# A recommendation tower on one core: the interaction columns multiplied as three fp32r calls on high and low parts

## What was changed

The column weights and the turned columns are each held as a high part and a low part in fp32r. The weights of the columns are loaded and split in tile 0 through the same staging buffer as the others, as three more chunks. Each chunk of columns takes three fp32r calls in place of one fp32 call: high by high, high by low, then, behind a new semaphore, low by high. VectorE makes the low part of the columns. ScalarE takes the columns ahead of the split of group 5 instead of behind it. In tiles 0 to 14 the first two of the four products of group 3 move ahead of the turns of groups 4 and 5.

```diff
--- before.py
+++ after.py
@@ -74,7 +74,8 @@
         w_lo = sb("w_lo", [P, NF, H1], fp32r)
-        w_cols = sb("w_cols", [P, NCC, H1])
+        w_cols_hi = sb("w_cols_hi", [P, NCC, H1], fp32r)
+        w_cols_lo = sb("w_cols_lo", [P, NCC, H1], fp32r)
         w_2 = sb("w_2", [P, K2, H2])
@@ -85,7 +86,8 @@
         ctx_rows = sb("ctx_rows", [P, TILES, NCTX])
-        cols_t = sb("cols_t", [P, NCC * P])
+        cols_hi = sb("cols_hi", [P, NCC * P], fp32r)
+        cols_lo = sb("cols_lo", [P, NCC * P], fp32r)
         h1 = sb("h1", [P, H1])
@@ -142,6 +144,7 @@
         s_cols_out = sem("s_cols_out")
+        s_cols_lo = sem("s_cols_lo")
         s_acc = sem("s_acc")
@@ -227,18 +230,20 @@
+            for n in range(FULL):
+                load_weights(NF + n)
+            c = NF + FULL
+            sp.wait_ge(s_w_lo, c - STAGES + 1)
+            sp.dma_start(stage[0:REST - 1, c % STAGES, :], w_top1[c * P:K1, :]
+                         ).then_inc(s_w_raw[c % STAGES], 16)
+            sp.dma_start(stage[REST - 1:REST, c % STAGES, :],
+                         b_top1.rearrange("(o n) -> o n", o=1)).then_inc(s_w_raw[c % STAGES], 16)
             with nc.allow_non_contiguous_dma(reason="one id of every row of ids"):
...
             sp.wait_ge(s_pe_t, NG)
-            sp.dma_start(w_cols[:, 0:FULL, :], w_top1[NF * D:(NF + FULL) * D, :].rearrange(
-                "(c p) n -> p c n", p=P)).then_inc(s_w_late, 16)
-            sp.dma_start(w_cols[0:REST - 1, FULL, :], w_top1[(NF + FULL) * D:K1, :]
-                         ).then_inc(s_w_late, 16)
-            sp.dma_start(w_cols[REST - 1:REST, FULL, :], b_top1.rearrange("(o n) -> o n", o=1)
-                         ).then_inc(s_w_late, 16)
             sp.dma_start(w_2[:, :, :], w_top2.rearrange("(k p) n -> p k n", p=P)
@@ -400,10 +405,17 @@
-            def multiply_chunk(t, n):
+            def multiply_chunk_high(t, n):
                 k = COL_CHUNKS[n][1]
-                return pe.matmul(ps_acc[:, t % 2, :], cols_t[0:k, n * P:(n + 1) * P],
-                                 w_cols[0:k, n, :], start=False, stop=(n == NCC - 1))
+                high = cols_hi[0:k, n * P:(n + 1) * P]
+                pe.matmul(ps_acc[:, t % 2, :], high, w_cols_hi[0:k, n, :], start=False, stop=False)
+                pe.matmul(ps_acc[:, t % 2, :], high, w_cols_lo[0:k, n, :],
+                          start=False, stop=False)
+
+            def multiply_chunk_low(t, n):
+                k = COL_CHUNKS[n][1]
+                return pe.matmul(ps_acc[:, t % 2, :], cols_lo[0:k, n * P:(n + 1) * P],
+                                 w_cols_hi[0:k, n, :], start=False, stop=(n == NCC - 1))
@@ -426,16 +438,24 @@
                 if t == 0:
-                    pe.wait_ge(s_w_late, 64)
+                    pe.wait_ge(s_w_late, 16)
+                    pe.wait_ge(s_w_lo, NF + NCC)
                 for n in range(NCC):
-                    last = multiply_chunk(t, n)
+                    multiply_chunk_high(t, n)
+                pe.wait_ge(s_cols_lo, t + 1)
+                for n in range(NCC):
+                    last = multiply_chunk_low(t, n)
                 last.then_inc(s_acc, 1)
...
                 pe.wait_ge(s_cols_out, t + 1 + n)
-                last = multiply_chunk(t, n)
-                if n == NCC - 1:
-                    last.then_inc(s_acc, 1)
+                multiply_chunk_high(t, n)
+
+            def multiply_last_low(t):
+                for n in range(NCC):
+                    pe.wait_ge(s_cols_lo, t + 1 + n)
+                    last = multiply_chunk_low(t, n)
+                last.then_inc(s_acc, 1)
@@ -502,11 +522,14 @@
                 multiply_group(t, 2)
+                for f in GROUPS[3][:2]:
+                    multiply(t, f)
                 turn_group(t, 4)
...
                     turn_columns(t - 1)
-                multiply_group(t, 3)
+                for f in GROUPS[3][2:]:
+                    multiply(t, f)
                 if t > 0:
@@ -559,6 +582,7 @@
             multiply_last_chunk(t, 2)
+            multiply_last_low(t)
             last_bias()
@@ -568,6 +592,12 @@
                 act.activation(w_hi[:, c, :], stage[:, c % STAGES, :],
+                               ACT.Copy).then_inc(s_w_hi, 1)
+
+            def split_column_weights(n):
+                c, k = NF + n, COL_CHUNKS[n][1]
+                act.wait_ge(s_w_raw[c % STAGES], 16 * (c // STAGES + 1 + n // FULL))
+                act.activation(w_cols_hi[0:k, n, :], stage[0:k, c % STAGES, :],
                                ACT.Copy).then_inc(s_w_hi, 1)
@@ -600,15 +630,15 @@
                     act.wait_ge(s_acc, t)
-                act.activation(cols_t[:, 0:FULL * P], ps_late[:, 0:FULL * P], ACT.Copy)
-                act.activation(cols_t[0:REST, FULL * P:NCC * P], ps_late[0:REST, FULL * P:NCC * P],
+                act.activation(cols_hi[:, 0:FULL * P], ps_late[:, 0:FULL * P], ACT.Copy)
+                act.activation(cols_hi[0:REST, FULL * P:NCC * P], ps_late[0:REST, FULL * P:NCC * P],
                                ACT.Copy).then_inc(s_cols_out, 1)
...
                     act.wait_ge(s_cols_t, t + 1 + n)
-                    act.activation(cols_t[0:k, n * P:(n + 1) * P], ps_gram[0:k, n, 0:P],
+                    act.activation(cols_hi[0:k, n * P:(n + 1) * P], ps_gram[0:k, n, 0:P],
                                    ACT.Copy).then_inc(s_cols_out, 1)
@@ -627,7 +657,7 @@
                     if t == 0:
-                        act.wait_ge(s_w_lo, NF)
+                        act.wait_ge(s_w_lo, NF + NCC)
                     else:
@@ -661,14 +691,17 @@
                             split_weights(c)
+                    if t > 0 and g == 5:
+                        take_columns(t - 1)
                     if t == 0 or g > 0:
...
                         place_context(t - 1)
-                    if t > 0 and g == 5:
-                        take_columns(t - 1)
                     if t > 0 and g == 6:
                         relu_h1(t - 1)
+                if t == 0:
+                    for n in range(NCC):
+                        split_column_weights(n)
                 for k in ACT_UNITS:
@@ -699,12 +732,38 @@
+            def split_column_weights(n):
+                c, k = NF + n, COL_CHUNKS[n][1]
+                dve.wait_ge(s_w_hi, c + 1)
+                dve.tensor_tensor(w_cols_lo[0:k, n, :], stage[0:k, c % STAGES, :],
+                                  w_cols_hi[0:k, n, :].bitcast(fp32),
+                                  ALU.subtract).then_inc(s_w_lo, 1)
+
             def split_group(t, g):
...
                                   ALU.subtract).then_inc(s_emb_lo, 1)
+
+            def split_columns(t):
+                dve.wait_ge(s_cols_out, t + 1)
+                if t > 0:
+                    dve.wait_ge(s_acc, t)
+                dve.tensor_tensor(cols_lo[:, 0:FULL * P], ps_late[:, 0:FULL * P],
+                                  cols_hi[:, 0:FULL * P].bitcast(fp32), ALU.subtract)
+                dve.tensor_tensor(cols_lo[0:REST, FULL * P:NCC * P],
+                                  ps_late[0:REST, FULL * P:NCC * P],
+                                  cols_hi[0:REST, FULL * P:NCC * P].bitcast(fp32),
+                                  ALU.subtract).then_inc(s_cols_lo, 1)
+
+            def split_last_columns(t):
+                dve.wait_ge(s_acc, t)
+                for n, (c, k) in enumerate(COL_CHUNKS):
+                    dve.wait_ge(s_cols_out, t + 1 + n)
+                    dve.tensor_tensor(cols_lo[0:k, n * P:(n + 1) * P], ps_gram[0:k, n, 0:P],
+                                      cols_hi[0:k, n * P:(n + 1) * P].bitcast(fp32),
+                                      ALU.subtract).then_inc(s_cols_lo, 1)
@@ -720,7 +779,7 @@
                 if t == 0 and k == 1:
-                    dve.wait_ge(s_w_lo, NF)
+                    dve.wait_ge(s_w_lo, NF + NCC)
                 for j in range(NJ):
@@ -804,6 +863,8 @@
                             split_weights(c)
+                    if t > 0 and g == 5:
+                        split_columns(t - 1)
                     if t == 0 or g > 1:
@@ -833,6 +898,7 @@
             pack_pairs(t, 0, POOL_FROM)
+            split_last_columns(t)
             layer_3(t - 1)
...
             last_layer_3(t)
```

## The program it belongs to

```python
e = jnp.stack([tbl_0[ids[:, 0]], ..., tbl_26[ids[:, 26]]], axis=1)      # 2048 x 27 x 128
inter = jnp.einsum('bfd,bgd->bfg', e, e)[:, _TRIU_I, _TRIU_J]           # 2048 x 351 pairs
h = jnp.concatenate([e.reshape(B, -1), inter, dense_ctx], axis=1)       # 3456 + 351 + 16 = 3823
h = jnp.maximum(h @ W_top1 + b_top1, 0.0)                               # 512
h = jnp.maximum(h @ W_top2 + b_top2, 0.0)                               # 256
y = h @ W_top3                                                          # 1
```

## The kernel as it stood

| | |
|---|---|
| time, median of 3 | 567.27 us |
| time of the profiled execution | 567.01 us |
| its span | 565.2 us |
| granted TensorE clock, mean | 0.991 of full speed |
| TensorE matmul busy | 525.5 us (93%) |
| GpSimd busy | 407.6 us (72%) |
| VectorE busy | 343.2 us (61%) |
| ScalarE busy | 232.8 us (41%) |
| fp32 products of the columns (L405) | 96 records, 44.1 us busy |
| chain that ended last | PE 42%, POOL 40%, issue 13%, DMA 4% |

### One profiled run, no edit

How to read it: one execution, slowest core, us unless ns; L and a number is a source line. 1 busy time by engine, 2 the same in 40 slices (tenths; PEclk the granted TensorE clock), 3 DMA queues, 4 the chain that set the end, 5 groups by cost and what they waited for, 6 DMA issues and landing times.

```text
span 565.2 us, 10614 instructions
## 1 busy us (share of the span) xinstructions
PE 525.5 (93%) x2578; PEld 477.0 (84%) x2578; DVE 343.2 (61%) x1140; ACT 232.8 (41%) x718; POOL 407.6 (72%) x443
## 2 busy tenths in 40 slices
PE   0687899899999999999999999999999999999998
PEld 0477889799988989889897998989898898979985
DVE  2655748366583746648374674837567484746764
ACT  3644244261624526253451625345162534516251
POOL 6777777777777777777777777777777777777701
PEclk9789999999999999999999999999999999999999
DMA  7756222222222122222222222222212222211200
GB/s 239 234 180 173 57 54 54 57 54 53 56 55 54 52 60 53 54 57 54 55 54 57 53 54 58 53 54 55 56 52 54 58 55 52 57 52 52 54 3 3
DMA packets 22179, 38.03 MB, mean 67 GB/s; under 512 B 9572, under 2 KB 11492, under 8 KB 22116
## 3 DMA queue, kind: packets, MB, share of 16 engines
q0 software_dynamic: 13600, 27.88, 18.8%
q1 hardware_dynamic: 8516, 9.46, 5.4%
HBM read 37.30 MB, written 0.01 MB: 66 GB/s over the span
## 4 chain that ended last, share of the span: by engine, by line
PE 42%; POOL 40%; issue 13%; DMA 4%; ACT 1%; DVE 0%; ACTq 0%; POOLq 0%; DVEq 0%
POOL emb L289 40%; PE ps_acc L347 9%; PE ps_acc L348 8%; PE ps_acc L349 8%; PE ps_gram L372 5%; PE ps_acc L405 5%; PE ps_t L318 4%; DMA emb<-in_tbl,idx 3%; PE ps_gram L450 2%; PE ps_gram L443 1%; PE ps_gram L401 1%; ACT g_buf L644 0%; PE ps_t L485 0%; DMA idx_first<-in_ids 0%; PE ps_acc L458 0%
## 5 line engine op out<-in xcount | busy, mean ns | idle before, releaser
L289 POOL DMA_INDIRECT emb<-in_tbl,idx x398 | 376.5, 946 | 121.4 <-issue 116.2
L347 PE MATMUL ps_acc<-w_hi,emb_x 128*128 128x512 f32 x432 | 196.1, 454 | 2.6 <-DVE emb_x L705 1.7
L348 PE MATMUL ps_acc<-w_lo,emb_x 128*128 128x512 f32 x432 | 173.8, 402 | 0.0
L726 DVE COPY g_buf<-ps_gram 32x112 f32<-32x112 f32 x480 | 129.6, 270 | 72.7 <-PE ps_gram L372 66.3
L349 PE MATMUL ps_acc<-w_hi,emb_x 128*128 128x512 f32 x432 | 173.5, 402 | 0.0
L579 ACT ACTIVATE emb_x<-ps_t 128x512 fp32r<-128x512 f32 (+1 forms) x111 | 63.2, 584 | 245.9 <-PE ps_t L318 226.9
L705 DVE TENSOR_TENSOR emb_x<-ps_t,emb_x 128x512 fp32r<-128x512 f32 (+1 forms) x111 | 72.6, 667 | 131.2 <-ACT emb_x L579 129.6
L635 ACT ACTIVATE g_buf<-ps_gram 32x112 f32<-32x112 f32 x480 | 122.7, 256 | 58.0 <-PE ps_gram L372 53.1
L347 PEld LDWEIGHTS ps_acc<-w_hi,emb_x 128*128 128x128 f32 x432 | 131.0, 303 | 8.2 <-issue 5.7
L348 PEld LDWEIGHTS ps_acc<-w_lo,emb_x 128*128 128x128 f32 x432 | 134.3, 311 | 0.6
L349 PEld LDWEIGHTS ps_acc<-w_hi,emb_x 128*128 128x128 f32 x432 | 131.8, 305 | 0.6
(11 more groups left out here) (69 smaller groups left out, 192.1 us busy)
## 6 DMA issues: line engine op xcount, KB each, us to landing
ahead<-in_tbl SPq DMA_DIRECT2D x896, 0.5 KB
g_buf<-in_W_top SPq DMA_DIRECT2D x27, 256.0 KB, 4.3
emb<-in_tbl,idx POOLq DMA_INDIRECT x398, 2.5
w_cols<-in_W_top SPq DMA_DIRECT2D x1, 512.0 KB
w<-in_W_top SPq DMA_DIRECT2D x1, 512.0 KB
emb<-in_tbl,idx_first POOLq DMA_INDIRECT x27, 2.5
w_cols<-in_W_top SPq DMA_DIRECT2D x1, 222.0 KB
idx<-in_ids SPq DMA_DIRECT2D x1, 216.0 KB, 4.6
```

What stands on the lines that cost most here:

```text
L289: pool.indirect_dma_start(out=emb[:, f * D:(f + 1) * D], out_offset=None, in_=tables[f], in_offset=bass.IndirectOffsetOnAxis(ap=rows, axis ...
L347: pe.matmul(acc, emb_part(0, f), w_hi[:, f, :], start=(f == 0), stop=False)
L348: pe.matmul(acc, emb_part(0, f), w_lo[:, f, :], start=False, stop=False)
L726: last = dve.tensor_copy(target, source)
```

## A guess before measuring

The prediction took GpSimd's gathers as the pace, with only TensorE's work behind its last gather wait counting. Savings of 1.41 + 0.47 + 0.47 + 0.2 = 2.55 us gave 564.7 us, range 564.0 to 565.9.

## Measured

About level: a run takes 0.47% less time than it did.

The changed kernel took 564.79 us (median of 6, 564.40 to 565.13) against 567.27 us before (median of 6, 567.03 to 567.95): a ratio of 0.9953, 95% interval 0.9942 to 0.9964. Its profiled execution took 564.87 us with a span of 563.1 us, 2.14 us and 2.1 us less than the one before.

A forecast was written before the change was run, and what follows sets the result against it.

The forecast's parts named there:

- GpSimd's gathers pace the kernel, and TensorE's savings before its last wait for one are lost: Whole kernel: GpSimd gathers without real pause, TensorE slightly faster; only savings behind its last gather wait, ending at 501.56 us, count.
- such waits about once a tile: TensorE before the change: it waits for a gather about once a tile, ten times and 12.9 us in all.
- The sum behind the wait: TensorE from the release in tile 14 to the end: four savings, 1.41 + 0.47 + 0.47 + 0.2 = 2.55 us.
- two features of group 3 that leave the stretch behind the release: Tile 14: three products take 2.11 us, so two products moved ahead of the wait save 1.41 us behind it.
- the fp32r columns in tile 14 and in tile 15: Nine fp32r calls take 2.11 us where the fp32 columns cost 2.58 us: 0.47 us less in each tile.
- the last tile's own columns: End of the kernel: these columns alternate with fp32 turns, so only 0.2 us of saving was counted there.
- these products fill the wait ahead of the release: Tile 14: two products of group 3, worth 1.41 us, move into TensorE's wait for the gather of group 5.
- Later gathers leave room for the shift: Last gather, landed at about 537.9 us, turned by TensorE at 540.82: 2.9 us of room for a shift of 2.35.
- The low parts of the columns: Last two tiles: one strongest way to the other side; they come late from VectorE and the kernel takes about 569 us.
- Tile 0 absorbs the extra weight chunks: Tile 0: three extra weight chunks are absorbed by later waits for gathers; no size given.
- extra weight traffic: Tile 0: one strongest way to the other side; it holds up the gathers and the kernel takes about 569 us.

## Afterwards

### Why the prediction was right, and where it was loose

**GpSimd's gathers pace the kernel, and TensorE's savings before its last wait for one are lost: right.** The prediction read this from gathers with 0.3 us between them and from TensorE's last wait for one, 1.37 us in tile 14, which ends at 501.56 us before and at 502.09 us after (the release). It counted such waits about once a tile; the ten lie unevenly, with one of 1 us or more in every second tile from tile 2 on, which leaves the argument as it is. Four variants were run on a second chip, where the kernel before took 566.23 us. With 0.70 us of extra products in each of eight tiles ahead of that wait the kernel took 564.25 us, ratio 0.9966 (0.9956 to 0.9977) to the kernel before, which overlaps the 0.9953 (0.9942 to 0.9964) of the change and is far from 5.6 us more; with two gathers left out and TensorE's work unchanged it took 562.32 us, ratio 0.9926, and the last gather came 2.4 us sooner counted from the 61st. So the column products that TensorE makes in tiles 1 to 13, 0.47 us a tile cheaper, bought nothing at the end.

**The sum behind the wait, 1.41 + 0.47 + 0.47 + 0.2 = 2.55 us: right.** This is the main cause of the faster time. The terms are two features of group 3 that leave the stretch behind the release, the fp32r columns in tile 14 and in tile 15, and the last tile's own columns. From the release to layer 3's last product on VectorE it was 61.34 us and is 58.68 us, 2.66 us less. Moving the products of the two features ahead of the turns gives 1.40 us of it alone (59.94 us in that stretch, kernel ratio 0.9979), the fp32r columns 1.29 us alone (60.05 us, ratio 0.9989). The larger part of the gain thus comes from an order that saves no work at all. The prediction said that these products fill the wait ahead of the release; the sum holds, but that picture does not: the wait in tile 14 stayed (1.37 us before, 1.20 us with the new order alone), and the moved work was taken up once, by earlier waits, which from 60 to 172 us sum to 1.3 us in place of 3.0. The last tile's columns gave about 0.32 us where 0.2 was counted without a row for it. They alternate with fp32 turns there, and of each chunk's calls the first is followed by the second after 0.31 to 0.33 us in place of 0.235.

In the trace the columns of a tile cost 2.58 us for six fp32 records, 0.43 us each, before, and 2.11 us for nine fp32r calls, 0.235 us each, after. The Trainium skill, FP8 and Floating Point Precision, TensorE Precision Notes, counts a true fp32 product as four passes through the array, with low by low as the fourth. By that count, an estimate, three calls would cost 0.75 of one fp32 product; the trace has 2.11 / 2.58 = 0.82, since an fp32r call takes 0.235 us where a quarter of an fp32 product is 0.86 / 4 = 0.215 us.

**Later gathers leave room for the shift: right, with little left.** Expected were 2.9 us of room for a shift of 2.35. After the change the last gather starts at 535.81 us; with the 2.54 us from start to release that the one of tile 14 needed (499.55 to 502.09) it is there at 538.35, and TensorE turns it at 539.01. The remaining 0.66 us is an estimate of what a further shift could still bring; no run tried it. The low parts of the columns, which could have come late from VectorE in the last two tiles, came in time: in the waits of the changed kernel no product of TensorE waits for them.

**Tile 0 absorbs the extra weight chunks: the step that was loose.** The prediction let later waits for gathers absorb the three chunks of column weights that now go through the staging buffer. That was loose in two ways. First, ScalarE could not split the third chunk before 47.87 us. Timeline of ScalarE in tile 0, after:

```profile
43.68 0.63 ACT L600 ACTIVATE w_cols_hi<-g_buf 128x512 fp32r<-128x512 f32 x1 [1.26 <-DMA g_buf<-in_W_top]
47.87 0.63 ACT L600 ACTIVATE w_cols_hi<-g_buf 112x512 fp32r<-112x512 f32 x1 [3.56 <-DMA g_buf<-in_b_top]
```

The chunks lie in the buffer that also takes the pair products, so these waited, and TensorE with them (timeline of TensorE):

```profile
50.43 1.85 PE L377 MATMUL ps_gram<-emb_x 128*128 128x224 f32 x6 [3.99 <-ACT g_buf L665]
```

The granted clock fell there too. The window from 36 to 64 us, before and after (the first number behind POOL's is the mean granted clock):

```profile
36.00:64.00 28.00, 21.79 (x114) 20.69 (x115) 19.30 (x46) 14.90 (x46) 21.29 (x23) 1.00 0.49 123
```

```profile
36.00:64.00 28.00, 19.48 (x90) 16.84 (x89) 17.43 (x46) 16.35 (x47) 21.40 (x22) 0.82 0.43 121
```

After TensorE had stood still for 2.10 us and begun again at 42.99 us, its products of 128x512 took 0.63 us in place of 0.40 us from 44.5 to 54 us: the level of 1.2 GHz and not 2.4 GHz. The first product of tile 1 that waits for VectorE starts at 63.42 us in place of 59.64, a lag of 3.8 us. Behind the turns of tile 0 TensorE first waits for a gather at 236.71 us, in tile 6, where it did so at 54.05, 103.85 and 169.98 us before. So the lag was paid off in the tiles up to 6, by the cheaper columns and by the lead that TensorE has over the gathers anyway. It did not move the end, as predicted, since TensorE waited again long before tile 14; but it used up all waits of tiles 1 to 5.

The Trainium skill, DMA: Bandwidth & Descriptors, Why a DMA increments its semaphore by 16 and not by 1, says that a transfer is spread over the largest number of engines up to 16 that divides the size of its outer dimension: by that rule, an estimate, the 111 partitions of the third chunk go over 3 engines. The trace agrees. What the queue of SyncE (q1) moved after the change, packets, MB and share of 16 engines, from 40.0 to 41.5 us, in chunks of 128 partitions, and from 43.5 to 45.5 us, when the third chunk was under way:

```profile
q1 hardware_dynamic: 255, 0.46, 84.2%
```

```profile
q1 hardware_dynamic: 366, 0.14, 26.1%
```

That is 307 GB/s and 70 GB/s, or 0.23 of the rate, near the 3/16 = 0.19 of the rule. The 2 KB row of the bias that lands on the same semaphore is too small to fill this time.

Second, some gathers came later. Of GpSimd's gathers nearly all take 0.95 us, but a few of the first 50 us take longer. Timeline of GpSimd after:

```profile
42.99 1.36 POOL L294 DMA_INDIRECT emb<-in_tbl,idx  x1 [0.30 <-issue]
44.65 1.20 POOL L294 DMA_INDIRECT emb<-in_tbl,idx  x1 [0.30 <-issue]
...
48.66 1.38 POOL L294 DMA_INDIRECT emb<-in_tbl,idx  x1 [0.30 <-issue]
```

In each of the four traces of kernels with fp32r columns (the changed kernel and three of its variants), at least one gather between 41 and 49 us is stretched, by 0.4 us or more; in the two traces with fp32 columns (the kernel before, and the new order alone) none is behind 38.4 us. Since nothing absorbs a late gather, this moves the end. Over the first 50 us the stretching sums to 2.03 us before and 2.55 us after, which is the 0.5 us that the release came later. Such sums differ from trace to trace (1.94 to 3.07 us in the six, and the lowest is of a kernel with fp32r columns), so that the weight traffic is the cause was not shown: no run changed it alone. The amount alone cannot be it. The prediction feared extra weight traffic, but there is none: q1 moves 9.46 MB in either kernel, and the core's DMA 198 GB/s on average over the first 60 us in both. What differs is when and how it goes: the third chunk, for one, is issued at 40.00 us in place of 43.09.

The forecast of 564.7 us came out at 564.79, nearer than the account supports. It left out the later gathers and counted the tail too low, and the executions of the changed kernel alone spread from 564.40 to 565.13 us. The range of 564.0 to 565.9 us is what the reasoning carries; the last tenth is luck.

### What to carry to other kernels

Where one engine paces a pipeline and a second is slightly faster, find the second engine's last wait for the first and add up only what lies behind it. Here the same saving ahead of that wait was worth nothing. An order can then be worth more than a cheaper operation: the products of two features, moved from behind the wait to ahead of it, gave 1.40 us without removing any work. Check at the same time what the change puts in the path of the pacing engine: here the release moved with the gathers, 0.5 us later with later gathers, and the last gather came 2.4 us sooner, counted from the 61st, with two fewer.

### What the runs showed of the hardware

GpSimd's indirect DMAs are so regular that the two chips can be told apart by them: from the 61st gather to the last, 364 steps, it took 455.36 and 455.42 us in the two traces of the first chip, and 454.53, 454.54 and 454.48 us in three traces of the other, where the median gather takes 0.944 us in place of 0.947. Since the gathers pace the kernel, that would account for 0.9 us of the 1.04 us by which the kernel before was faster there (566.23 against 567.27 us); the kernel before has no trace from that chip to show it. A comparison at this size has to be made on one chip.
